# A combine stage replaced by accumulating scatters into DRAM (graph layer and top-2 expert layer, one core)

## The chip, the cores and the metric

The kernel runs on one core of a Trainium2 chip. The metric is the device time of one execution in microseconds (us). A profiled execution lists instructions per engine: PE (TensorE, with its weight loads as PEld), DVE (VectorE), ACT (ScalarE), POOL (GpSimd), SP (SyncE), and the 16 DMA engines.

## What is computed

N = 4096 rows of C = 256 channels, E = 8 experts of hidden width F = 512, two experts per row. Everything is float32. The layer norms have no weights.

```python
A = adj + eye(N); d = rsqrt(sum(A, 1)); A_hat = A * d[:, None] * d[None, :]
x = x + elu((A_hat @ layernorm(x)) @ w)                      # "x2" below
xn = layernorm(x)
logits = xn @ gate_w + gate_b
vals, idx = top_k(logits, 2); weight = softmax(vals)
y_e = relu(xn @ w1[e] + b1[e]) @ w2[e] + b2[e]               # for the two experts e of a row
x = x + sum over the two experts of weight_e * y_e
```

## The kernel before

The work is written as four blocks, one after the other; at a block's end all engines meet.

`graph_layer` streams adj in from DRAM, computes x2 block by block into the SBUF tensor `acc` (128 x 32 x 256), and stores the normalised rows `xh` to the DRAM tensor `rows` (L252 to L254: SP waits for `xh_ready` and issues one 512 KB store per block of 512 rows, eight in all). It holds `elu + 1 + x` in `acc`: the 1 of elu isn't taken off there (L520).

`route` (L699 on) finds each row's two experts and their weights `wts` on DVE (L837 to L839), sorts the 8192 (row, expert) pairs by expert into 71 tiles (`SLOTS`) of 128 and writes two index lists: `ids`, the row of `rows` that each lane of a tile reads, and `dst`, the row of the DRAM tensor `parts` that it writes (L897 to L905). Unused lanes write to 128 pad rows. SP loads the second layer's weights meanwhile (L774 to L777), and after them the biases `b1a` (L779).

`experts` takes the 71 tiles. A tile is gathered (POOL, L1024), transposed (PE, L1126), split into a high and a low part `xgr`, `xgl` (ACT L1054, DVE L1078), multiplied by w1 in three terms (PE L1115), given its bias (`h`, DVE L1074), transposed (PE L1146), passed through relu and split (`hr` ACT L1059, `hl` DVE L1094), multiplied by w2 (PE L1138), given its bias (`yo`, DVE L1089), and scattered to `parts` (POOL, L1032).

Stage q on each engine, in program order (each engine runs its own list and waits on semaphores):

- PE: first product of tile q; transposes of tile q+1's rows; second product of tile q-1; transposes of tile q's h
- ACT: `xgr` of tile q+1; `hr` of tile q
- DVE: `h` of tile q; `xgl` of tile q+1; `yo` of tile q-1; `hl` of tile q
- POOL: gathers of tiles 0 to 3 first, then for each q: scatter(q), gather(q+4). scatter(q) waits for `yo` of q and for scatter(q-1) to have landed. The gathered tiles have four buffers (RG = 4), `yo` has two

`combine` (L1152 on) loads both parts of each row (SP, L1183, 32 loads of 256 KB), multiplies the second by its weight and takes off the 1 (ACT, L1190), adds the first, weighed, to `acc` (DVE, L1202), adds the second (DVE, L1207), and stores 16 pieces of 256 KB to the output (ACT's queue, L1175).

Of the kernel before, what the change touches and what calls it, by code (L numbers as in the profile page):

```python
# [31 lines left out]
PAD_ROW = 2 * N  # L32
# [81 lines left out]
def graph_layer(nc, ctx, x, adj, adj_rows, w, gate_w, gate_b, const, rows, consts, at_const, acc, lg,  # L114
# [96 lines left out]
    rows_stored = [sem(f"rows_stored{k}") for k in range(2)]  # L211
    lg_ready = sem("lg_ready")
# [3 lines left out]
    rows_v = rows.rearrange("(b t p) c -> b p t c", t=SUB, p=P)  # L216
# [11 lines left out]
    def _(sp):  # L228
# [23 lines left out]
        def store_rows(i):  # L252
            sp.wait_ge(xh_ready, i + 1)
            sp.dma_start(rows_v[i], xh[:, i % 2, :, :]).then_inc(rows_stored[i % 2], 16)  # L254

        load_pair(0)
        for b in items:
            load_item(b)
            if b.n == 2 * SUB - 2:
                sp.dma_start(consts[:, :], const).then_inc(const_loaded, 16)  # L260
            if b.kind == PROD and b.n_prod in x_due:
# [18 lines left out]
        for k in range(2):  # L280
            sp.wait_ge(rows_stored[k], 16 * (NB // 2))

# [416 lines left out]
def route(nc, ctx, weights, b1, consts, at, lg, wts, ids, dst, tile_expert, b1a, b1_loaded):  # L699
# [25 lines left out]
    diff_ready = sem("diff_ready")  # L725
    exp_ready = sem("exp_ready")
# [10 lines left out]
    col = sb("col", [P, 8, NT])  # L737
    tot = sb("tot", [P, E, NT])
# [61 lines left out]
    def _(dve):  # L800
# [37 lines left out]
        step(dve.reciprocal(wts[:, 0, :], col[:, 4, :]))  # L838
        step(dve.tensor_tensor(wts[:, 1, :], wts[:, 0, :], col[:, 3, :], ALU.mult))  # L839
# [110 lines left out]
def experts(nc, ctx, b1a, b1_loaded, b2, rows, parts, consts, at, ids, dst, tile_expert, weights):  # L950
# [13 lines left out]
    RG = 4  # L964
    b2a = sb("b2a", [P, E, C])
    xg = sb("xg", [P, RG, C])
# [5 lines left out]
    yo = sb("yo", [P, 2, C])  # L972

# [6 lines left out]
    yo_stored = [sem(f"yo_stored{i}") for i in range(2)]  # L980
    b2_loaded = sem("b2_loaded")
    xg_turned = sem("xg_turned")
# [31 lines left out]
    @block.sync  # L1014
    def _(sp):
        sp.wait_ge(xg_loaded[0], 16)
        sp.dma_start(b2a[:, :, :], b2.rearrange("e f -> (e f)").partition_broadcast(P)).then_inc(b2_loaded, 16)

    @block.gpsimd
    def _(pool):  # L1020
        def gather(q):
            if q >= RG:
                pool.wait_ge(xg_turned, q - RG + 1)
            pool.indirect_dma_start(xg[:, q % RG, :], None, rows,  # L1024
# [18 lines left out]
        pool.wait_ge(yo_stored[0], 16 * ((SLOTS + 1) // 2))  # L1043
        pool.wait_ge(yo_stored[1], 16 * (SLOTS // 2))

    @block.scalar
    def _(act):
        def stage(q, k4, known):
# [6 lines left out]
            if not is_int(q) or 0 <= q < SLOTS:  # L1055
# [3 lines left out]
                act.activation(hr[:, k, :], ps_ht[:, k, :], ACT.Relu).then_inc(h_high, 1)  # L1059

# [3 lines left out]
    def _(dve):  # L1064
        def stage(q, k4, known):
# [10 lines left out]
            if not is_int(q) or q + 1 < SLOTS:  # L1076
                dve.wait_ge(xg_high, q + 2)
                dve.tensor_tensor(xgl[:, :], ps_xt[:, 0, 0:C], xgr[:, :].bitcast(F32),  # L1078
                                  ALU.subtract).then_inc(xg_low, 1)
            known.ahead()  # L1080
            if not is_int(q) or q >= 1:
                e = known.of(-1)
                dve.wait_ge(o_made, q)
                if is_int(q) and q == 1:
                    dve.wait_ge(b2_loaded, 16)
                if not is_int(q) or q >= 3:

                    dve.wait_ge(yo_stored[1 - k], q * 8 - (8 if k else 16))
# [63 lines left out]
def combine(nc, ctx, parts, out, acc, wts):  # L1152


    def sem(name):
        return ctx.enter_context(nc.semaphore(name))

    CT = 2
    NBATCH = NT // CT

    y = ctx.enter_context(nc.sbuf_tensor("y", [P, 2, NT, C], F32))
    y_loaded = [sem(f"y_loaded{b}") for b in range(NBATCH)]
    second = sem("second")
    first_added = sem("first_added")
    out_ready = sem("out_ready")
    out_stored = sem("out_stored")
    parts_v = parts[0:2 * N, :].rearrange("(k b t p) c -> k b p t c", k=2, t=CT, p=P)
    out_v = out.rearrange("(b t p) c -> b p t c", t=CT, p=P)

    def batch(b):  # L1170
        return slice(b * CT, (b + 1) * CT)

    def store(act, b):
        act.wait_ge(out_ready, b + 1)
        act.dma_start(out_v[b], acc[:, batch(b), :]).then_inc(out_stored, 16)  # L1175

    block = ctx.enter_context(nc.Block())

    @block.sync
    def _(sp):  # L1180
        for b in range(NBATCH):
            for k in range(2):
                sp.dma_start(y[:, k, batch(b), :], parts_v[k, b]).then_inc(y_loaded[b], 16)  # L1183

    @block.scalar
    def _(act):
        for b in range(NBATCH):
            act.wait_ge(y_loaded[b], 32)
            for t in range(b * CT, (b + 1) * CT):
                last = act.activation(y[:, 1, t, :], y[:, 1, t, :], ACT.Copy, bias=-1.0, scale=wts[:, 1, t:t + 1])  # L1190
            last.then_inc(second, 1)
            if b:
                store(act, b - 1)
        store(act, NBATCH - 1)
        act.wait_ge(out_stored, 16 * NBATCH)

    @block.vector
    def _(dve):
        for b in range(NBATCH):
            dve.wait_ge(y_loaded[b], 32)  # L1200
            for t in range(b * CT, (b + 1) * CT):
                last = dve.scalar_tensor_tensor(acc[:, t, :], y[:, 0, t, :], wts[:, 0, t:t + 1], acc[:, t, :],  # L1202
                                                ALU.mult, ALU.add)
            last.then_inc(first_added, 1)
            dve.wait_ge(first_added, b + 1)
            dve.wait_ge(second, b + 1)  # L1206
            dve.tensor_tensor(acc[:, batch(b), :], acc[:, batch(b), :], y[:, 1, batch(b), :],  # L1207
                              ALU.add).then_inc(out_ready, 1)


def graph_then_experts(nc, x, adj, adj_rows, w, gate_w, gate_b, w1, b1, w2, b2, const, out):
    at, width = const_slices()
    rows = nc.dram_tensor("rows", [N, C], F32, kind="Internal").ap()
    parts = nc.dram_tensor("parts", [2 * N + P, C], F32, kind="Internal").ap()
    with ExitStack() as whole:
# [5 lines left out]
        wts = sb(whole, "wts", [P, 2, NT])  # L1221
# [3 lines left out]
        acc = sb(whole, "acc", [P, NT, C])  # L1225
        with ExitStack() as until_combine:
            weights = Weights(nc, until_combine, w1, w2)
            with ExitStack() as ctx:
                graph_layer(nc, ctx, x, adj, adj_rows, w, gate_w, gate_b, const, rows, consts, at, acc, lg,
                            weights)  # L1230
            weights.w2r, weights.w2l = weights.tensor("w2r", KF, C), weights.tensor("w2l", KF, C)
            b1a = sb(until_combine, "b1a", [P, E, F])
            b1_loaded = until_combine.enter_context(nc.semaphore("b1_loaded"))
            with ExitStack() as ctx:  # L1234
                route(nc, ctx, weights, b1, consts, at, lg, wts, ids, dst, tile_expert, b1a, b1_loaded)
            with ExitStack() as ctx:
                experts(nc, ctx, b1a, b1_loaded, b2, rows, parts, consts, at, ids, dst, tile_expert, weights)
        with ExitStack() as ctx:
            combine(nc, ctx, parts, out, acc, wts)
# [34 lines left out]
```

## Time and profile before

| | us |
|---|---|
| median of 3 runs | 904.45 |
| lowest, highest | 903.56, 906.61 |
| the profiled execution, its own time | 902.67 |
| its span, first to last instruction | 900.9 |

| engine | busy us | share of the span |
|---|---|---|
| PE | 696.7 | 77% |
| DVE | 547.5 | 61% |
| ACT | 432.0 | 48% |
| POOL | 222.9 | 25% |

The shares are means over stages that differ: a stage's own rows say what ends last in it. In a row of a timeline, the bracket at the end is the idle time of the engine before the instruction and what ended it. Times of single instructions are given in us or ns as the view has them.

### The profile page before, as it was taken

The numbers are of one execution on the slowest core, as the hardware profiler recorded it, in microseconds if no ns is written. First come the engines' busy times: TensorE is split into PE (matmuls) and PEld (weight loads), VectorE is DVE, ScalarE is ACT, GpSimd is POOL, SyncE is SP. The second block draws the span as 40 slices with busy tenths as digits, with TensorE's granted clock in tenths as the row PEclk, the third lists the DMA queues.
The fourth block names the chain that finished last, engine by engine and source line by source line (L and its number), as shares of the span: only waits on it lengthen the run. The fifth ranks groups of instructions, "written<-read, shape, count | busy, mean of one in ns | idle before, by whom it ended". The sixth has DMA issues, their size and how long they took to land. (4 is left out here: it accounts for less than half of the span.)

```text
span 900.9 us, 12197 instructions
## 1 busy us (share of the span) xinstructions
PE 696.7 (77%) x3692; PEld 588.0 (65%) x3693; DVE 547.5 (61%) x958; ACT 432.0 (48%) x553; POOL 222.9 (25%) x229
## 2 busy tenths in 40 slices
PE   0499799989989999788788232299999999999800
PEld 0377578868867887777678121188888888888700
DVE  2445677786768675555563859655555555555546
ACT  5787778777767644444455433122222222222223
POOL 2000200050011001111121810135555555455300
PEclk9999999999999999889888555589999999999955
DMA  9999899999999953333325132322222222222169
GB/s 369 394 422 397 356 395 417 411 412 415 410 384 344 401 234 117 141 138 142 116 72 183 52 128 81 134 71 74 74 66 76 70 70 70 70 66 74 54 225 340
DMA packets 58472, 190.62 MB, mean 212 GB/s; under 512 B 6144, under 2 KB 35072, under 8 KB 41792
## 3 DMA queue, kind: packets, MB, share of 16 engines
q1 hardware_dynamic: 47264, 167.30, 47.4%
q0 software_dynamic: 6816, 18.62, 6.5%
q10 hardware_dynamic: 4352, 4.20, 1.3%
q8 instruction: 22, 0.36, 0.2%
q14 instruction: 18, 0.15, 0.0%
HBM read 172.40 MB, written 17.69 MB: 211 GB/s over the span
## 5 line engine op out<-in xcount | busy, mean ns | idle before, releaser
L593 PE MATMUL ps_prod<-w1l,w1r 128*128 128x512 f32 x344 | 139.9, 407 | 50.1 <-ACT w1l L334 36.0
L492 DVE TENSOR_TENSOR w1l<-raw,w1l 128x2048 fp32r<-128x2048 f32 x43 | 99.1, 2304 | 77.9 <-ACT w1l L334 77.8
L324 ACT ACTIVATE raw<-raw 128x2048 f32<-128x2048 f32 x64 | 122.3, 1912 | 34.5 <-DMA raw<-adj_rows_in 34.5
L595 PE MATMUL ps_prod<-w1l,w1r 128*128 128x512 f32 x344 | 138.2, 402 | 0.0
L593 PEld LDWEIGHTS ps_prod<-w1l,w1r 128*128 128x128 f32 x344 | 67.1, 195 | 67.2 <-issue 53.1
L334 ACT ACTIVATE w1l<-raw 128x2048 fp32r<-128x2048 f32 x43 | 82.1, 1910 | 50.2 <-POOL raw L289 19.9
L1059 ACT ACTIVATE hr<-ps_ht 128x512 fp32r<-128x512 f32 x71 | 42.6, 600 | 117.5 <-PE ps_ht L1146 117.5
L1032 POOL DMA_INDIRECT parts<-yo,dst x71 | 70.1, 988 | 115.6 <-DVE yo L1089 112.5
L1138 PE MATMUL ps_o<-w2r,hr 128*128 x284 | 85.6, 301 | 3.7 <-issue 2.1
L1024 POOL DMA_INDIRECT xg<-rows,ids x71 | 69.1, 973 | 70.8 <-POOLq L1234 48.1
L599 PE MATMUL ps_prod<-w1l,w1r 128*128 128x512 f32 x344 | 85.0, 389 | 0.0
L1138 PE MATMUL ps_o<-w2l,hr 128*128 x284 | 80.3, 283 | 0.0
L1138 PE MATMUL ps_o<-w2r,hl 128*128 x284 | 80.3, 283 | 0.0
L595 PEld LDWEIGHTS ps_prod<-w1l,w1r 128*128 128x128 f32 x344 | 67.2, 195 | 14.0
L599 PEld LDWEIGHTS ps_prod<-w1l,w1r 128*128 128x128 f32 x344 | 64.6, 188 | 13.5
L492 DVE TENSOR_TENSOR third<-raw,third 128x2048 fp32r<-128x2048 f32 x21 | 48.1, 2290 | 39.9 <-ACT third L334 39.9
L1054 ACT ACTIVATE xgr<-ps_xt 128x256 fp32r<-128x256 f32 x71 | 27.4, 385 | 91.9 <-PE ps_xt L1126 91.9
L593 PE MATMUL ps_prod<-third,w1r 128*128 128x512 f32 x168 | 66.3, 394 | 5.3 <-DVE acc L502 4.7
L1089 DVE TENSOR_TENSOR yo<-ps_o,b2a 128x256 f32<-128x256 f32 x71 | 30.1, 425 | 64.5 <-PE ps_o L1138 64.5
L1094 DVE SCALAR_TENSOR_TENSOR hl<-ps_ht,hr 128x512 fp32r<-128x512 f32 x71 | 49.1, 691 | 32.2 <-ACT hr L1059 32.2
L289 POOL TENSOR_TENSOR raw<-raw,consts 128x128 f32<-128x128 f32 x32 | 17.9, 591 | 192.6 <-DMA raw<-adj_in 192.6
L595 PE MATMUL ps_prod<-third,w1r 128*128 128x512 f32 x168 | 65.5, 390 | 0.0
(135 smaller groups left out, 1455.6 us busy)
## 6 DMA issues: line engine op xcount, KB each, us to landing
raw<-adj_rows_in SPq DMA_DIRECT2D x64, 1024.0 KB, 9.6
raw<-adj_in SPq DMA_DIRECT2D x64, 1024.0 KB, 9.1
y<-parts SPq DMA_DIRECT2D x32, 256.0 KB, 8.9
xs<-x_in SPq DMA_DIRECT2D x4, 1024.0 KB, 10.7
xs<-x_in SPq DMA_DIRECT2D x8, 512.0 KB, 3.9
rows<-xh SPq DMA_DIRECT2D x8, 512.0 KB, 5.3
raw<-w_in SPq DMA_DIRECT2D x8, 512.0 KB, 8.4
b1a<-w_in SPq DMA_DIRECT2D x8, 512.0 KB, 3.6
```

What stands on the lines that cost most here:

```text
L324: act.activation(whole, whole, ACT.Copy, accum_out=sum_a[:, b.tile, b.half:b.half + 1]).then_inc(summed_a, 1)
L334: act.activation(a_hi[b.n_prod % HB], raw[:, b.slot, :, :], ACT.Copy).then_inc(a_high, 1)
L492: dve.tensor_tensor(a_lo[b.n_prod % HB], raw[:, b.slot, :, :], a_hi[b.n_prod % HB].bitcast(F32), ALU.subtract).then_inc(a_low, 1)
L593: pe.matmul(out, zh[:, a, at], hi[:, a, :], start=b.first and a == 0, stop=False, skip_group_check=True)
L595: pe.matmul(out, zl[:, a, at], hi[:, a, :], start=False, stop=False, skip_group_check=True)
L599: last = pe.matmul(ps_prod[:, b.group % 2, c, :], zh[:, a, c * P:(c + 1) * P], lo[:, a, :], start=False, stop=b.last and a == SUB - 1, ski ...
L1024: pool.indirect_dma_start(xg[:, q % RG, :], None, rows, bass.IndirectOffsetOnAxis(ap=ids[:, q:q + 1].bitcast(U32), axis=0)).then_inc(xg_lo ...
L1032: pool.indirect_dma_start(parts, bass.IndirectOffsetOnAxis(ap=dst[:, q:q + 1].bitcast(U32), axis=0), yo[:, q % 2, :], None).then_inc(yo_st ...
L1059: act.activation(hr[:, k, :], ps_ht[:, k, :], ACT.Relu).then_inc(h_high, 1)
L1089: dve.tensor_tensor(yo[:, 1 - k, :], ps_o[:, 1 - k, 0:C], b2a[:, bass.ds(e, 1), :].rearrange("p e f -> p (e f)"), ALU.add).then_inc(o_read ...
L1094: dve.scalar_tensor_tensor(hl[:, k, :], ps_ht[:, k, :], 0.0, hr[:, k, :].bitcast(F32), ALU.max, ALU.subtract).then_inc(h_low, 1)
L1138: last = pe.matmul(ps_o[:, 1 - k, 0:C], lhs, rhs, start=(c == 0 and n == 0), stop=(c == KF - 1 and n == 2))
```

## The change

- The DRAM tensor `parts` (both outputs of each row) is replaced by `sums` (N + 128 rows). `graph_layer` stores x2 into it, one more 512 KB store from SP per block, and clears nothing: the pad rows are filled from the constants.
- `rows` gets two more columns: the two expert weights of each row. `route` stores them (SP, 4096 pieces of 8 bytes) after the last weight load and waits for that store before it goes on. A gather brings a row's weights along.
- `route` writes `picks`, for each lane of each tile whether it is the row's first or second expert, and `dst` is now a row of `sums`.
- `experts`: POOL takes 1 off `b2a` once. DVE makes the weight `wt` of each lane in two one-column instructions per tile (`weigh`), after `xgl`. ACT multiplies `yo` by it into `yw`, after `hr`. The scatter takes `yw`, waits for `yw_ready`, and adds to `sums` in DRAM (`compute_op=ALU.add`). `yo` no longer waits for a scatter, `yw` does.
- `combine` is gone. When all scatters have landed, SP, in the same block, copies `sums` to the output, DRAM to DRAM, in four parts of 1 MB, 8 KB pieces.

```diff
@@ store_rows in graph_layer
             sp.wait_ge(xh_ready, i + 1)
             sp.dma_start(rows_v[i], xh[:, i % 2, :, :]).then_inc(rows_stored[i % 2], 16)
+            sp.wait_ge(x2_ready, i + 1)
+            sp.dma_start(sums_v[i], acc[:, i * SUB:(i + 1) * SUB, :]).then_inc(x2_stored, 16)
...
@@ sync in route
             weights.load(sp, n, stage[n % STAGES])
+        sp.wait_ge(wts_ready, 1)
+        sp.dma_start(rows.rearrange("(t p) c -> p t c", p=P)[:, :, C:GW], wts[:, :, :]).then_inc(wts_stored, 16)
+        sp.wait_ge(wts_stored, 16)
         sp.wait_ge(weights.low_ready, Weights.COUNT)
...
@@ vector in route
         step(dve.tensor_scalar(pad[:, :], v[:, :], 0.0, None, ALU.is_lt))
-        step(dve.tensor_scalar(tf[:, :], K("row").broadcast_to([P, SLOTS]), float(PAD_ROW + P), None, ALU.add))
+        step(dve.tensor_scalar(picks[:, 1, :], v[:, :], float(N), None, ALU.is_ge))
+        step(dve.tensor_scalar(picks[:, 0, :], v[:, :], float(N), None, ALU.is_lt))
+        step(dve.tensor_scalar(v[:, :], v[:, :], 0.0, None, ALU.max))
+        step(dve.scalar_tensor_tensor(v[:, :], picks[:, 1, :], -float(N), v[:, :], ALU.mult, ALU.add))
+        step(dve.tensor_copy(ids[:, :], v[:, :]))
+        step(dve.tensor_scalar(tf[:, :], K("row").broadcast_to([P, SLOTS]), float(N), None, ALU.add))
         step(dve.tensor_tensor(tf[:, :], tf[:, :], pad[:, :], ALU.mult))
         step(dve.tensor_tensor(dst[:, :], tf[:, :], v[:, :], ALU.add))
-        step(dve.tensor_scalar(tf[:, :], v[:, :], float(N), -float(N), ALU.is_ge, ALU.mult))
-        step(dve.tensor_scalar(v[:, :], v[:, :], 0.0, None, ALU.max))
-        step(dve.tensor_tensor(ids[:, :], tf[:, :], v[:, :], ALU.add))
...
@@ sync in experts
+        sp.wait_ge(yw_added[0], 16 * ((SLOTS + 1) // 2))
+        sp.wait_ge(yw_added[1], 16 * (SLOTS // 2))
+        for b in range(OUT_PARTS):
+            each = slice(b * (N // OUT_PARTS), (b + 1) * (N // OUT_PARTS))
+            sp.dma_start(out[each, :].rearrange("(p r) c -> p (r c)", p=P),
+                         sums[each, :].rearrange("(p r) c -> p (r c)", p=P)).then_inc(out_stored, 16)
+        sp.wait_ge(out_stored, 16 * OUT_PARTS)
...
@@ gpsimd in experts
             if q >= RG:
                 pool.wait_ge(xg_turned, q - RG + 1)
+                pool.wait_ge(wt_ready, q - RG + 1)
...
         def scatter(q):
-            pool.wait_ge(o_ready, q + 1)
+            pool.wait_ge(yw_ready, q + 1)
             if q >= 1:
-                pool.wait_ge(yo_stored[1 - q % 2], 16 * ((q + 1) // 2))
-            pool.indirect_dma_start(parts,
+                pool.wait_ge(yw_added[1 - q % 2], 16 * ((q + 1) // 2))
+            pool.indirect_dma_start(sums,
                                     bass.IndirectOffsetOnAxis(ap=dst[:, q:q + 1].bitcast(U32), axis=0),
-                                    yo[:, q % 2, :], None).then_inc(yo_stored[q % 2], 16)
+                                    yw[:, q % 2, :], None, compute_op=ALU.add).then_inc(yw_added[q % 2], 16)
...
+        pool.wait_ge(b2_loaded, 16)
+        pool.tensor_scalar(b2a[:, :, :], b2a[:, :, :], -1.0, None, ALU.add).then_inc(b2_lowered, 1)
         for q in range(SLOTS):
             scatter(q)
             if q + RG < SLOTS:
                 gather(q + RG)
...
@@ scalar in experts, after hr
+            if not is_int(q) or q >= 1:
+                act.wait_ge(o_ready, q)
+                act.wait_ge(wt_ready, q)
+                if not is_int(q) or q >= 3:
+                    act.wait_ge(yw_added[1 - k], q * 8 - (8 if k else 16))
+                g = (k4 - 1) % RG
+                act.activation(yw[:, 1 - k, :], yo[:, 1 - k, :], ACT.Copy, scale=wt[:, g:g + 1]
+                               ).then_inc(yw_ready, 1)
...
@@ vector in experts, after xgl
+                weigh(q + 1, (k4 + 1) % RG)
...
+        def weigh(n, g):
+
+            dve.wait_ge(xg_loaded[g], n * 4 + (16 - 4 * g))
+            if not is_int(n) or n >= RG:
+                dve.wait_ge(yw_ready, n - RG + 1)
+            dve.tensor_tensor(wt_first[:, n_parity(g):n_parity(g) + 1], xg[:, g, C + 1:GW], picks_at(1, n), ALU.mult
+                              ).then_inc(wt_first_made, 1)
+            dve.wait_ge(wt_first_made, n + 1)
+            dve.scalar_tensor_tensor(wt[:, g:g + 1], xg[:, g, C:C + 1], picks_at(0, n),
+                                     wt_first[:, n_parity(g):n_parity(g) + 1], ALU.mult, ALU.add
+                                     ).then_inc(wt_ready, 1)
```

## Rows read from the trace of the kernel before

**Rows 1.** Stages: from:to, us; busy us of PE, PEld, DVE, ACT, POOL; clock, DMA, GB/s

```profile
100.00:200.00 100.00, 93.55 (x402) 75.76 (x401) 80.36 (x141) 75.90 (x69) 21.83 (x24) 0.98 0.98 397
...
440.00:480.00 40.00, 35.56 (x196) 31.34 (x195) 20.42 (x50) 18.62 (x35) 9.56 (x7) 0.91 0.34 118
...
600.00:850.00 250.00, 243.52 (x1603) 212.73 (x1601) 143.09 (x266) 65.60 (x133) 129.25 (x132) 1.00 0.22 70
...
862.40:898.30 35.90, 0.00 (x0) 0.00 (x0) 24.90 (x48) 14.51 (x32) 0.00 (x0) 0.50 1.01 344
```

**Rows 2.** POOL's timeline, expert loop: start us, length us, engine, line

```profile
702.23 0.99 POOL L1032 DMA_INDIRECT parts<-yo,dst  x1 [1.34 <-DVE yo L1089]
703.52 0.97 POOL L1024 DMA_INDIRECT xg<-rows,ids  x1 [0.30 <-PE ps_xt L1126]
705.83 0.99 POOL L1032 DMA_INDIRECT parts<-yo,dst  x1 [1.34 <-DVE yo L1089]
```

**Rows 3.** PE's timeline in the same stage, first instruction of each part

```profile
704.71 0.60 PE L1146 MATMUL ps_ht<-consts,h 128*128 128x128 f32 x4
...
706.54 0.38 PE L1126 MATMUL ps_xt<-consts,xg 128*128 128x128 f32 x2
706.80 0.35 PE L1138 MATMUL ps_o<-w2r,hr 128*128 x1
```

**Rows 4.** DVE's and ACT's timelines in the same stage

```profile
703.87 0.41 DVE L1078 TENSOR_TENSOR xgl<-ps_xt,xgr 128x256 fp32r<-128x256 f32 x1
705.12 0.42 DVE L1089 TENSOR_TENSOR yo<-ps_o,b2a 128x256 f32<-128x256 f32 x1 [0.84 <-PE ps_o L1138]
...
705.34 0.60 ACT L1059 ACTIVATE hr<-ps_ht 128x512 fp32r<-128x512 f32 x1 [1.60 <-PE ps_ht L1146]
```

**Rows 5.** DMA issues of POOL, all: count, median us from issue to landing

```profile
xg<-rows,ids POOLq DMA_INDIRECT x71, 2.8
parts<-yo,dst POOLq DMA_INDIRECT x71, 2.4
```

**Rows 6.** Waits, 600 to 850 us: us in total, times, longest us

```profile
PEld ps_xt L1126 <- DMA xg<-rows,ids: 8.0, 11, 1.4
```

**Rows 7.** Timeline of the end: last scatter, all loads, last store

```profile
856.26 0.97 POOL L1032 DMA_INDIRECT parts<-yo,dst  x1 [2.63 <-DVE yo L1089]
862.37 26.05 SPq L1183 DMA_DIRECT2D y<-parts  x32
...
898.31 0.38 ACTq L1175 DMA_DIRECT2D out<-acc  x1
```

**Rows 8.** The combine's scaled copy: duration ns min/median/max, first and last start

```profile
L1190 ACT ACTIVATE y<-y,wts x32: 492/500/510, 865.9 to 897.0; 128x256 f32<-128x256 f32 x32
```

**Rows 9.** DVE beside POOL's tensor_tensor (timeline), and POOL's tensor_scalar (ns)

```profile
501.75 0.17 DVE L446 TENSOR_SCALAR rs<-rsi 128x4 int32<-128x4 int32 x1
501.79 18.46 POOL L696 TENSOR_TENSOR w1l<-raw,w1r 128x1024 fp32r<-128x1024 f32 x8 [3.67 <-ACT w1r L691]
...
504.20 2.29 DVE L449 SCALAR_TENSOR_TENSOR rs<-rs 128x4 f32<-128x4 f32 x1
...
L295 POOL TENSOR_SCALAR xs<-xs,rstd,nmr x32: 552/556/2587, 12.5 to 273.1; 128x256 f32<-128x256 f32 x32
```

**Rows 10.** The loop's start: b2a's load and landing (median us), first hl

```profile
582.83 0.34 SPq L1017 DMA_DIRECT2D b2a<-b_in  x1
...
590.17 0.69 DVE L1094 SCALAR_TENSOR_TENSOR hl<-ps_ht,hr 128x512 fp32r<-128x512 f32 x1 [1.38 <-ACT hr L1059]
...
b2a<-b_in SPq DMA_DIRECT2D x1, 1024.0 KB, 4.9
```

**Rows 11.** Last weight loads on SP, first gather (timelines); packets from 858 to 901 us

```profile
531.00 27.20 SPq L686 DMA_DIRECT2D b1a<-w_in  x8
...
579.79 1.17 POOL L1024 DMA_INDIRECT xg<-rows,ids  x1 [48.10 <-POOLq L1234]
...
DMA packets 13084, 12.64 MB, mean 294 GB/s; under 512 B 784, under 2 KB 13072, under 8 KB 13082
```

More of the change, by code:

```diff
@@ L31 @@
 SLOTS = 2 * NT + E - 1
-PAD_ROW = 2 * N
+GW = C + 2
 FAR = 3.0e38
@@ L111, in step, with graph_layer @@
         self.eng.wait_ge(self.sem, self.n)
-def graph_layer(nc, ctx, x, adj, adj_rows, w, gate_w, gate_b, const, rows, consts, at_const, acc, lg,
+def graph_layer(nc, ctx, x, adj, adj_rows, w, gate_w, gate_b, const, rows, sums_out, consts, at_const, acc, lg,
                 weights):
@@ L215, in graph_layer @@
     x_block = x.rearrange("(b t p) c -> b p t c", t=SUB, p=P)
-    rows_v = rows.rearrange("(b t p) c -> b p t c", t=SUB, p=P)
+    rows_v = rows[:, 0:C].rearrange("(b t p) c -> b p t c", t=SUB, p=P)
+    sums_v = sums_out[0:N, :].rearrange("(b t p) c -> b p t c", t=SUB, p=P)
     adj_rows_v = adj_rows.rearrange("(n p) (h j) -> n h p j", p=P, h=2)
@@ L281, in _ @@
             sp.wait_ge(rows_stored[k], 16 * (NB // 2))
+        sp.wait_ge(x2_stored, 16 * NB)
+        sp.wait_ge(pads_stored, 16)
     @block.gpsimd
@@ L696, in low_part, with route @@
         eng.tensor_tensor(low, buffer, high.bitcast(F32), ALU.subtract).then_inc(self.low_ready, 1)
-def route(nc, ctx, weights, b1, consts, at, lg, wts, ids, dst, tile_expert, b1a, b1_loaded):
+def route(nc, ctx, weights, b1, consts, at, lg, rows, picks, ids, dst, tile_expert, b1a, b1_loaded):
     def sb(name, shape, dt=F32):
@@ L725, in route @@
     diff_ready = sem("diff_ready")
+    wts_ready = sem("wts_ready")
+    wts_stored = sem("wts_stored")
     exp_ready = sem("exp_ready")
@@ L837, in _ @@
         step(dve.tensor_scalar(col[:, 4, :], col[:, 3, :], 1.0, None, ALU.add))
-        step(dve.reciprocal(wts[:, 0, :], col[:, 4, :]))
-        step(dve.tensor_tensor(wts[:, 1, :], wts[:, 0, :], col[:, 3, :], ALU.mult))
+        step(dve.reciprocal(wts[:, :, 0], col[:, 4, :]))
+        dve.tensor_tensor(wts[:, :, 1], wts[:, :, 0], col[:, 3, :], ALU.mult).then_inc(wts_ready, 1)
         dve.wait_ge(counts_ready, 1)
@@ L947, in ahead, with experts @@
             self.of(1)
-def experts(nc, ctx, b1a, b1_loaded, b2, rows, parts, consts, at, ids, dst, tile_expert, weights):
+def experts(nc, ctx, b1a, b1_loaded, b2, rows, sums, out, consts, at, picks, ids, dst, tile_expert, weights):
     def sb(name, shape, dt=F32):
@@ L964, in experts @@
     RG = 4
+    OUT_PARTS = 4
     b2a = sb("b2a", [P, E, C])
-    xg = sb("xg", [P, RG, C])
+    xg = sb("xg", [P, RG, GW])
+    wt = sb("wt", [P, RG])
+    wt_first = sb("wt_first", [P, 2])
     xgr = sb("xgr", [P, C], F32R)
@@ L979, in experts @@
     xg_loaded = [sem(f"xg_loaded{i}") for i in range(RG)]
-    yo_stored = [sem(f"yo_stored{i}") for i in range(2)]
+    yw_added = [sem(f"yw_added{i}") for i in range(2)]
+    wt_first_made = sem("wt_first_made")
+    wt_ready = sem("wt_ready")
+    yw_ready = sem("yw_ready")
+    out_stored = sem("out_stored")
     b2_loaded = sem("b2_loaded")
+    b2_lowered = sem("b2_lowered")
     xg_turned = sem("xg_turned")
@@ L1064, in _, with n_parity, picks_at @@
     def _(dve):
+        def weigh(n, g):
[8 more added lines that the diff above has]
+                                     ).then_inc(wt_ready, 1)
+        def n_parity(g):
+            return g % 2
+        def picks_at(k, n):
+            return picks[:, k, bass.ds(n, 1)] if not is_int(n) else picks[:, k, n:n + 1]
         def stage(q, k4, known):
@@ L1149, in _ @@
         stages(pe, stage)
[L1152 to L1208, printed above, removed]
@@ L1211, in graph_then_experts @@
 def graph_then_experts(nc, x, adj, adj_rows, w, gate_w, gate_b, w1, b1, w2, b2, const, out):
     at, width = const_slices()
-    rows = nc.dram_tensor("rows", [N, C], F32, kind="Internal").ap()
-    parts = nc.dram_tensor("parts", [2 * N + P, C], F32, kind="Internal").ap()
+    rows = nc.dram_tensor("rows", [N, GW], F32, kind="Internal").ap()
+    sums = nc.dram_tensor("sums", [N + P, C], F32, kind="Internal").ap()
     with ExitStack() as whole:
@@ L1224, in graph_then_experts @@
         tile_expert = sb(whole, "tile_expert", [P, SLOTS], I32)
[L1225 to L1237, printed above, removed]
-        with ExitStack() as ctx:
-            combine(nc, ctx, parts, out, acc, wts)
+        weights = Weights(nc, whole, w1, w2)
+        with ExitStack() as ctx:
+            acc = sb(ctx, "acc", [P, NT, C])
+            graph_layer(nc, ctx, x, adj, adj_rows, w, gate_w, gate_b, const, rows, sums, consts, at, acc, lg,
+                        weights)
+        weights.w2r, weights.w2l = weights.tensor("w2r", KF, C), weights.tensor("w2l", KF, C)
+        b1a = sb(whole, "b1a", [P, E, F])
+        b1_loaded = whole.enter_context(nc.semaphore("b1_loaded"))
+        with ExitStack() as ctx:
+            route(nc, ctx, weights, b1, consts, at, lg, rows, picks, ids, dst, tile_expert, b1a, b1_loaded)
+        with ExitStack() as ctx:
+            experts(nc, ctx, b1a, b1_loaded, b2, rows, sums, out, consts, at, picks, ids, dst, tile_expert, weights)
 def constants():
```

13 lines of the change are left out of this document (8 added, 5 removed).

## The prediction, made before the changed kernel was timed

> **What bounds the kernel now.** I read the stages first [rows 1]: columns to 480 us (DMA and TensorE), the routing stretch, then, up to 856 us, the expert loop, and a last stretch from 862 to 898 us. In the loop TensorE is busy 243.52 of 250 us at a granted clock of 1.00, and DMA is at 0.22. In the last stretch TensorE does nothing and the DMA engines are at 1.01: the combine is pure transfer, 12.6 MB (two 4.19 MB halves of `parts` in, 4.19 MB out) at 344 GB/s. The change removes that stretch and puts its work into the loop, so the question is how much room a loop stage has.
>
> A stage is 3.60 us. TensorE's order is the transposes of the next tile (706.54), the second product of the last one (706.80), the transposes of h (704.71 in the stage before, so 708.31 here), the next first product [rows 3]. It looks bound by TensorE alone. But POOL's order matters too [rows 2]: scatter(q) at 702.23, gather(q+4) at 703.52, next scatter at 705.83. Four buffers suggest that a gather runs far ahead; it doesn't. gather(q+4) is queued behind scatter(q), which waits for yo(q), and tile q's output is made while tile q+1 is in its first product. The gather at 703.52 feeds the transposes at 706.54, two stages after the second product that released it. It lands 2.8 us after issue [rows 5], so only some 0.1 to 0.2 us are left, and TensorE already waited for it 11 times between 600 and 850 us, 8.0 us in all [rows 6].
>
> That closed chain, over two stages: transposes of x to transposes of h 708.31 - 706.54 = 1.77; to yo 705.12 - 704.71 = 0.41 [rows 3, 4]; yo's start to the scatter 705.83 - 705.12 = 0.71; scatter to gather 1.29 [rows 2]; gather to transposes 2.85 (landing 2.8 and a handoff) to 3.02 (as observed). Sum 7.03 to 7.20, against 2 x 3.60 = 7.20. TensorE and this chain are level.
>
> **The loop, where the change adds.** The scatter now waits for yw, a scaled copy that ScalarE makes of yo. ScalarE's order puts it behind hr: hr starts at 705.34 and ends at 705.94 [rows 4], so yw starts at about 705.98, lasts 0.50 (the nearest row, the combine's scaled copy of the same size [rows 8]), and with the 0.29 us that lie now between yo's end (705.54) and the scatter it releases POOL at 706.77. That is 0.94 later than 705.83. Nothing behind the scatter on POOL can pass it: the gather moves by 0.94 too. The chain becomes 7.97 to 8.14, a stage 3.99 to 4.07 instead of 3.60. Issue of an accumulating scatter isn't in the trace: between the plain 0.99 and twice that (one more source per row), so 0 to 0.5 more per stage; no gain is possible, since it does all that the plain one does. I take a value near the plain row, and +0.45 per stage in all. 67 gathers (tiles 4 to 70) feed such stages: 67 x 0.45 = +30.2 us. The occasional late gathers of [rows 6] stay on top, as they are now.
>
> What of the loop costs nothing: DVE's two one-column instructions per tile, about 0.2 each as in [rows 9], lie in the 0.84 us that DVE idles before yo [rows 4]; without that cover they would cost 0.4 per stage. The 8 more bytes per gathered row: under 1%. ScalarE's wait for an earlier scatter (two tiles back) is over two stages old.
>
> **The accumulating scatter's landing.** POOL waits for scatter(q) to land before scatter(q+1). Plain: 2.4 us [rows 5]. With the old rows read first: not below 2.4, and at most a read and then a write one after the other, 2.8 + 2.4 = 5.2. If both sources are read side by side: 2.4, plus 0.4 by which a gather (which reads DRAM) is slower than a scatter, plus 0.33 for as much data again (131 KB at 397 GB/s [rows 1]), plus something for issue: 3.4. I take that. It decides from 3.9 us up, where landing and a handoff of 0.15 pass the new stage of 4.05.
>
> **The tail, where it takes away.** Now: last scatter at 856.26, span's end at 900.9 [rows 7], 44.6 us. After: yw on top, with a handoff, 0.29 + 0.50 = 0.8; landing 3.4; SP, waiting in the same block, goes on in 0.1 (the block change that lies before 862.37 goes). The copy `sums` to `out` is 4.19 MB from DRAM to DRAM, which no row shows. Lower bound: each byte once, at the load rate of 397 GB/s: 10.6 us. Upper: each byte counted as a read and a write, at the combine's 344 GB/s: 24.4. I take read and write counted both at 397 GB/s, 21.1, because the combine, the only stretch that mixes both directions, is nearer to it than a pure load. Plus 1.9 fixed: the last store, issued at 898.31, took 2.6 to the end, of which its 262 KB are 0.7. So 0.8 + 3.4 + 0.1 + 23.0 = 27.3, and the gain is 17.3 us (27.8 with the copy at 10.6, 14.0 with it at 24.4).
> The Trainium skill ("DMA: Bandwidth & Descriptors", Latency and other measured facts) gives 207 to 214 GB/s per direction for copies between DRAM tensors whose rows don't lie at a large power of two apart. By that the copy is 19.6 us and the sum 1.5 lower.
>
> **The start of the loop.** POOL now subtracts 1 from b2a (128x2048) before the first scatter. b2a lands at 582.83 + 4.9 = 587.7 [rows 10]; a 128x256 tensor_scalar on POOL takes 0.55 undisturbed [rows 9], so at most 8 x 0.55 = 4.4, to 592. While POOL ran a tensor_tensor, DVE's four-column instructions with SBUF inputs took 2.29 instead of 0.17, one per POOL instruction [rows 9]. DVE's weight step of tile 1 comes about 588.8 and has SBUF inputs only: it is held to 592, and hl(0), now at 590.17, comes some 2 us later: +2.0 (0 to 4).
>
> **Route and graph.** Two more dependent DVE steps before the first gather: 2 x 0.2 = +0.4. The store of the weights is 4096 pieces of 8 bytes. The combine's 13084 packets in 35.9 us over 16 engines are 44 ns each [rows 1, 11], so 256 per engine take 11.3 us, or 22.5 if a piece costs twice. SP can issue it at 558.2 (531.00 + 27.20) and the first gather follows the routing at 579.8, all [rows 11]: covered by 20 us, 0 to +2, I take 0. The eight stores of x2 (0.52 MB, 1.3 us each) fall where DMA is at 0.34 [rows 1]: 0, 1.3 if the last is late.
>
> **Sum.** 900.9 - 17.3 + 30.2 + 2.0 + 0.4 = 916.2 of span. The profiled execution took 902.67, 1.8 outside its span: 918.0. The median 904.45 lies 1.8 above the profiled one: **919.8 us**.
>
> **Rivals.**
> A: the accumulating scatter sets the pace (lands after more than 3.9 us). For it: it must read DRAM and then write it, and 0.5 us more than I take are enough. Against it: a gather's read of DRAM costs only 0.4 more than a scatter's read of SBUF [rows 5]. At 4.4 us the stage is 4.55, 67 x 0.95 = 63.7 instead of 30.2: 953; at 5.2 it is 1007. Chance 0.23.
> B, on the other side: the gather's lateness isn't felt. The price of the loop is then 0 and the time 919.8 - 30.2 = 889.6, 879 with a copy at the lower bound. It decides if gather to transposes can shrink from 2.85 to about 2.1, so that the 0.94 is absorbed, or if tiles are fed another way than I read. Against it: the 11 waits of [rows 6] show no reserve. Chance 0.15.
> C: DVE's weight step is held by POOL's issue of gather and scatter, as it was by POOL's tensor_tensor [rows 9]. It would then end up to 0.7 late, yo with it, and yw by 0.1 to 0.4, 0.05 to 0.2 per stage: 923 to 933. The Trainium skill ("SBUF — State Buffer", Who interferes with whom) has a DVE instruction with two SBUF inputs held up only by a GpSimd instruction that reads SBUF. By that rule C costs nothing if the issue of an indirect DMA only writes there, while the 2.0 of the start stands; its row above agrees, and no row shows such a DVE instruction beside an indirect DMA. Chance 0.10.
> D: the forecast but the copy at its lower bound: 909; with the loop at its lower end (67 x 0.39 = 26.1) 905. Chance 0.10.
> The forecast itself has 0.42.
>
> **How the numbers follow.** A measurement here tells 0.3% (2.7 us) from no change. Slower than 907.2: forecast 0.42, A 0.23, C 0.10 and 0.03 of D (909), 0.78. Within: the rest of D, 0.07. Faster than 901.7: B, 0.15. The range leaves out most of B and the upper half of A: 897 to 955. A clock below 1.00 in a loop that is 89% busy (the stretch from 440 us, 89% busy, had 0.91 [rows 1]) would add 0.09 per stage, 6 us, inside it.
>
> **What would show it.** TensorE waits before the transposes of x for `xg` about 0.4 us in nearly every stage; scatters are some 4.05 us apart; each starts 0.3 after yw. If instead POOL waits for the earlier scatter's landing, A is right; if scatters stay 3.6 apart, B. The copy shows as four transfers, 21 us from first issue to the end if my bound is right, 12 if D is. hl(0) 2 us late shows the start. A landing over 3.9 us or a stage that stays at 3.6 makes the prediction wrong.

## The result, and the profile after

The changed kernel takes 955.1 us (median, 954.1 to 956.5) against 904.0 for the kernel before, timed beside it: ratio 1.056, interval 1.053 to 1.059, slower. The forecast was 919.8, with a range that ended at 955.0. The sign was right, the size wrong by 35 us. The profiled execution took 955.92 with a span of 954.1, 53.2 more than the 900.9 of before.

The stages first, with the columns of [rows 1]:

```profile
100.00:200.00 100.00, 93.66 (x407) 75.80 (x407) 79.73 (x141) 75.15 (x69) 21.65 (x24) 1.00 0.98 394
440.00:480.00 40.00, 28.89 (x146) 26.10 (x147) 21.31 (x43) 19.74 (x33) 9.04 (x6) 0.77 0.27 93
620.00:880.00 260.00, 208.89 (x1344) 173.74 (x1344) 140.75 (x337) 83.02 (x168) 144.53 (x112) 1.00 0.36 57
939.10:954.00 14.90, 0.00 (x0) 0.00 (x0) 0.00 (x0) 0.00 (x0) 0.00 (x0) 0.50 0.82 282
```

The first stage is as it was. From 440 to 480 us TensorE and the DMA engines do less than before, at a clock of 0.77 for 0.91: a first sign of a loss there, no more, for the later kernel is at another point of its work in that window. In the loop TensorE is busy 208.89 of 260 us, 80% where it was 97%, at the same clock of 1.00. The clock plays no part there; TensorE waits. For what, the waits of 620 to 880 us say (us in total, times, longest), to be read against [rows 6]:

```profile
PEld ps_xt L1186 <- DMA xg<-rows,ids: 71.8, 54, 2.5
POOL sums L1065 <- DMA sums<-yw,dst: 69.5, 41, 2.3
...
POOL sums L1065 <- ACT yw L1099: 29.3, 15, 2.5
```

TensorE waits for gathered rows, as forecast, but 1.3 us a time and not 0.4. POOL waits, ahead of 41 scatters of 56, for the landing of the scatter before, which the forecast had only as rival A. Ahead of the other 15 it waits for yw, so the gather's chain of the forecast is not far behind the landings. The DMA issues (count, median us to landing), answering to [rows 5]:

```profile
xg<-rows,ids POOLq DMA_INDIRECT x71, 2.8
sums<-yw,dst POOLq DMA_INDIRECT x71, 3.8
...
out<-sums SPq DMA_DIRECT2D x4, 9.8
```

and the page's group of the scatter (busy us, mean ns of one, idle time ahead of it and what ended most of it):

```profile
L1065 POOL DMA_INDIRECT sums<-yw,dst x71 | 113.1, 1593 | 129.0 <-DMA sums<-yw,dst 90.5
```

The adding scatter occupies POOL for 1.59 us (before 0.99) and lands after 3.8 (before 2.4). The chain that ended last, in a stretch of the loop (start us, length us, what), is made of such landings and the way to the next scatter:

```profile
699.67 3.74 DMA sums<-yw,dst
703.41 0.02 issue
703.43 0.02 POOLq L1064
703.45 0.52 issue
703.97 0.02 POOLq L1056
703.98 0.19 issue
704.18 3.86 DMA sums<-yw,dst
```

The landing takes 3.74, then 0.77 pass on POOL from the landing to the next scatter: 4.51. Over the whole loop (first scatter 609.9, last 935.3, 70 steps) a tile takes 325.4 / 70 = 4.65 us, where it took 262.5 / 70 = 3.75. These are means: before, most steps are 3.60 and a few last up to 5.07.

Four marks cut the span: the last logits, the first gather, the first scatter and the last. Of after:

```profile
543.03 0.42 DVE L576 TENSOR_TENSOR lg<-ps_gate,gb 128x256 f32<-128x256 f32 x1 [9.38 <-PE ps_gate L640]
...
593.25 1.18 POOL L1057 DMA_INDIRECT xg<-rows,ids  x1 [48.66 <-POOLq L1234]
...
L1065 POOL DMA_INDIRECT sums<-yw,dst x71: 1547/1594/1647, 609.9 to 935.3; - x71
```

and of before, whose last logits start at:

```profile
530.05 0.42 DVE L568 TENSOR_TENSOR lg<-ps_gate,gb 128x256 f32<-128x256 f32 x1 [9.38 <-PE ps_gate L632]
```

| part | before, us | after, us | difference | forecast |
|---|---|---|---|---|
| start to the last logits | 530.05 | 543.03 | +13.0 | 0 |
| to the first gather | 49.7 | 50.2 | +0.5 | +0.4 |
| to the first scatter | 14.0 | 16.7 | +2.7 | +2.0 |
| to the last scatter | 262.5 | 325.4 | +62.9 | +30.2 |
| to the end | 44.6 | 18.8 | -25.8 | -17.3 |
| sum | 900.9 | 954.1 | +53.2 | +15.3 |

### The profile page after: what moved, and what is told of

It is laid out like the page before. It is cut to its first block and busy times, and to the rows that moved or that the text cites. A ratio compares the mean times of both kernels' runs of the same rounds, so it can differ in the third digit from the quotient of the medians.

```text
span 954.1 us, 12738 instructions
## 1 busy us (share of the span) xinstructions
PE 701.9 (74%) x3692; PEld 580.2 (61%) x3693; DVE 551.5 (58%) x1054; ACT 452.2 (47%) x592; POOL 272.8 (29%) x230
## 5 line engine op out<-in xcount | busy, mean ns | idle before, releaser
L1065 POOL DMA_INDIRECT sums<-yw,dst x71 | 113.1, 1593 | 129.0 <-DMA sums<-yw,dst 90.5
L1186 PE MATMUL ps_xt<-consts,xg 128*128 128x128 f32 x142 | 31.3, 303 | 66.0 <-DMA xg<-rows,ids 65.5
L297 POOL TENSOR_TENSOR raw<-raw,consts 128x128 f32<-128x128 f32 x32 | 17.7, 586 | 200.8 <-DMA raw<-adj_in 200.8
L1186 PEld LDWEIGHTS ps_xt<-consts,xg 128*128 128x128 f32 x142 | 15.0, 143 | 95.1 <-DMA xg<-rows,ids 94.2
L601 PE MATMUL ps_prod<-third,w1r 128*128 128x512 f32 x168 | 67.3, 401 | 6.8 <-DVE acc L510 6.1
L1137 DVE TENSOR_TENSOR xgl<-ps_xt,xgr 128x256 fp32r<-128x256 f32 x71 | 30.1, 424 | 67.2 <-ACT xgr L1087 66.7
## 6 DMA issues: line engine op xcount, KB each, us to landing
xs<-x_in SPq DMA_DIRECT2D x4, 1024.0 KB, 10.5
```

The costliest lines, as they stand in the source:

```text
L601: pe.matmul(out, zh[:, a, at], hi[:, a, :], start=b.first and a == 0, stop=False, skip_group_check=True)
L1065: pool.indirect_dma_start(sums, bass.IndirectOffsetOnAxis(ap=dst[:, q:q + 1].bitcast(U32), axis=0), yw[:, q % 2, :], None, compute_op=ALU. ...
L1186: last = pe.transpose(ps_xt[:, 0, c * P:(c + 1) * P], xg[:, g, c * P:(c + 1) * P], ident)
```

## The experiments

Theory 1 is the forecast's: the gather sits behind a scatter that waits for yw, with an issue near the plain one's 0.99. Theory 2 is rival A: the accumulating scatter's landing sets the pace. Each time stands beside a kernel before of 904.0 to 905.7 us on the same chip. A time without a ratio is that of one execution, and single executions of the kernel before lay between 901.2 and 906.6.

**A storing scatter in place of the adding one.** The result then lacks the sums; all else stays.

```diff
-  yw[:, q % 2, :], None, compute_op=ALU.add).then_inc(yw_added[q % 2], 16)
+  yw[:, q % 2, :], None).then_inc(yw_added[q % 2], 16)
```

> The changed kernel with the scatters storing instead of adding (the rows of sums are overwritten by the weighed expert tile, so the sum over experts and x2 is left out of the output). Theory 1, POOL's order: the gather is queued behind a scatter that now waits for yw, so the chain over two stages is 7.97 to 8.14 us with the plain issue of 0.99 us, and a stage 4.0 to 4.1 us: the 70 stages from the first to the last scatter take 280 to 290 us instead of 325.4, in all 915 to 922 us. Theory 2, only the landing of the accumulating scatter: with a plain landing of 2.4 us nothing is left of the loss, the stretch is that of the kernel before, 262.5 us, in all about 892 us.

917.88 us. The loop runs from 608.8 to 898.3, 4.14 a tile. The chain shows POOL no longer going on as soon as the scatter lands:

```profile
701.84 2.43 DMA sums<-yw,dst
704.26 0.02 issue
704.29 0.02 POOLq L1064
704.31 1.37 issue
705.67 0.02 POOLq L1056
705.69 0.22 issue
705.91 2.43 DMA sums<-yw,dst
```

From the landing to the next scatter it is 0.02 + 0.02 + 1.37 + 0.02 + 0.22 = 1.65, not 0.77, and the waits (620 to 880 us) name yw:

```profile
POOL sums L1065 <- ACT yw L1099: 109.9, 60, 3.1
```

So the loop's 62.9 splits: 289.5 - 262.5 = 27.0 us come from weighing before the scatter (forecast 30.2, or 26.1 at its lower end), and 325.4 - 289.5 = 35.9 from the scatter being an adding one. This is a split in one order; the next runs show that the two do not simply add.

**The gather ahead of the scatter.** gather(q+4) is issued before scatter(q), so that it no longer waits for yw(q).

```diff
-            scatter(q)
             if q + RG < SLOTS:
                 gather(q + RG)
+            scatter(q)
```

> The changed kernel with POOL issuing gather(q+4) ahead of scatter(q) instead of behind it; nothing is left out. Theory 1, POOL's order alone: the chain is cut and a stage falls to TensorE's 3.6 us, 255 us from the first to the last scatter, in all about 885 us. Theory 2, the landing of the accumulating scatter sets the pace (3.8 us and 0.75 to the next issue): stages stay at 4.55 to 4.6 us, 320 us for the stretch, in all about 950 us, and TensorE waits for h or o instead of xg.

955.2 us, loop 325.5: no gain at all. Whatever the gather waited for, something else holds the same 4.65. Under theory 1 this edit would have given back the 27 us and more. Theory 2 has the size right, but not that TensorE would wait for h or o: it still waits for gathered rows (620 to 880 us):

```profile
PEld ps_xt L1186 <- DMA xg<-rows,ids: 64.8, 50, 2.7
```

and ScalarE's yw waits for the DMA, in the tail for instance

```profile
929.32 0.51 ACT L1099 ACTIVATE yw<-yo,wt 128x256 f32<-128x256 f32 x1 [3.99 <-DMA sums<-yw,dst]
```

Both are the same chain seen from behind. yw has two buffers, so yw(q) waits for scatter(q-2) to land. This is the last yw (tile 70); it starts when the scatter issued at 925.45 (tile 68) lands, while scatters 69 and 70 are still to come, at 929.95 and 934.45. With scatters as the slowest part POOL falls a tile behind, and gathers, yw and TensorE all queue up behind it.

**The same move in the kernel before.**

```diff
-            scatter(q)
             if q + RG < SLOTS:
                 gather(q + RG)
+            scatter(q)
```

> The kernel before with POOL issuing gather(q+4) ahead of scatter(q). If the chain through POOL was level with TensorE, as I read it, the waits of TensorE for xg (8.0 us from 600 to 850 us) go and the time falls by 6 to 10 us, to about 896 us. If the gather had reserve, nothing changes: 904 us.

900.11 us, less of a gain than the 6 to 10 expected. Timed again, over six executions:

> The kernel before with gather(q+4) ahead of scatter(q), the same as the single look that took 900.1, now timed to see what the gather's place alone is worth there: 898 to 901, ratio 0.994 to 0.998, since the 8.0 us of waits for xg are all that it can give. If it is worth more (below 890), the combined version owes its gain to the gather's place and not to the changed combine.

899.84, against 904.78 beside it: ratio 0.993 (0.991 to 0.995), some 5 us and clear of noise, just outside the expected 0.994 to 0.998. TensorE's waits for xg are no longer among the waits listed, and the loop is 258 us (596.1 to 853.9; 599.1 to 857.2 in the second profile) for 262.5. The reading of [rows 2 to 6], that gathers run level with TensorE there, holds, and 4.5 us of the loop was all it cost.

**The stores of x2 alone.** The kernel before with eight stores of `acc` to a DRAM tensor that nothing reads, placed as the change places them.

```diff
             sp.dma_start(rows_v[i], xh[:, i % 2, :, :]).then_inc(rows_stored[i % 2], 16)
+            sp.wait_ge(x2_ready, i + 1)
+            sp.dma_start(sums_v[i], acc[:, i * SUB:(i + 1) * SUB, :]).then_inc(x2_stored, 16)
```

> The kernel before with one part of the change alone: the eight stores of x2 (512 KB each) into a DRAM tensor that nothing reads, on SP right behind the stores of the normalised rows. If these stores are what made the graph stage 13 us longer, routing starts 10 to 13 us later than before and the time is 914 to 917 us. If it was the longer row pitch of rows or the run, 904 to 906 us.

912.28 us, 8 us above the 904.0 beside it and a little below the 914 expected, with the last logits at 539.71, 9.7 later than before: most of the graph stage's 13.0 comes from these stores.

**The stores of x2 behind the next block's loads.** The changed kernel; each store waits on SP's queue until the next block's two adj loads are issued.

```diff
             sp.dma_start(rows_v[i], xh[:, i % 2, :, :]).then_inc(rows_stored[i % 2], 16)
+
+        def store_x2(i):
             sp.wait_ge(x2_ready, i + 1)
             sp.dma_start(sums_v[i], acc[:, i * SUB:(i + 1) * SUB, :]).then_inc(x2_stored, 16)
...
             if b.n_prod >= LEAD and b.last:
+                if b.i >= 4:
+                    store_x2(b.i - 4)
                 load_again(b.i)
```

> The changed kernel, with each store of x2 moved on SP's queue: it stands behind the next block's two adjacency loads instead of ahead of them. The theory of the graph stage: the 13.0 us come from these stores delaying the loads queued behind them (1.6 us per block), so the last logits instruction, at 543.03 now and 530.05 in the kernel before, comes at 531 to 535, and the time is 944 to 948. The rival, that the 4.19 MB more of stores cost DMA time wherever they stand: it stays at 540 or later, and the time above 952.

950.66 us, last logits at 535.13, 7.9 earlier. The mark is 0.1 above its forecast, the total 2.7 above the upper end. SP's timeline shows what the place changes. The changed kernel:

```profile
426.73 0.51 SPq L257 DMA_DIRECT2D rows<-xh  x1
427.28 0.51 SPq L259 DMA_DIRECT2D sums<-acc  x1
427.83 2.92 SPq L246 DMA_DIRECT2D raw<-adj_in  x2
```

and with the stores moved:

```profile
422.46 0.51 SPq L257 DMA_DIRECT2D rows<-xh  x1
423.01 1.97 SPq L246 DMA_DIRECT2D raw<-adj_in  x2
425.02 0.49 SPq L261 DMA_DIRECT2D sums<-acc  x1
```

Moved, the pair of loads is handed over 0.55 earlier relative to the store of rows, and in 1.97 instead of 2.92 us. A mean DMA share of a third does not tell what stands in line at one moment. What the loads do to TensorE shows in the one wait of this stage that grew, ahead of the second product's matmuls, for `ml` from DVE. The kernel before and the changed one (busy us, mean ns; idle us before them and what ended it):

```profile
L613 PE MATMUL ps_out<-wr,mh 128*128 128x256 f32 x64 | 24.6, 385 | 26.6 <-DVE ml L514 26.5
...
L621 PE MATMUL ps_out<-wr,mh 128*128 128x256 f32 x64 | 24.2, 378 | 37.1 <-DVE ml L522 37.0
```

It is 33.6 with the stores alone and 30.7 with them moved. The matmuls themselves took no longer, so a lower clock is not the loss. Further up, POOL's waits for the adj loads are 192.6 to 194.4 us in the three kernels without the stores, 196.5 to 200.8 in the seven with them in the change's place, and 193.2 to 195.5 in the three with them moved. How the delay goes from the loads to `ml` was not followed step by step. How much belongs to the stores is uncertain by the spread of the mark itself: three profiles of kernels without them have the last logits at 530.05, 533.01 and 535.37 (the latter two are the gather's move in the kernel before), while seven with them in the change's place lie between 539.71 and 543.03, and three with them moved between 533.88 and 536.68. The means are 532.8, 541.5 and 535.2. So of the 13.0 some 9 us are the change, and the rest is an early profile of before and a late one of after. The kernel before with the stores alone lies 6.9 above the first mean, so up to 2 of the 9 can belong to other parts of the change, the longer rows of `rows` for one; no run parts them.

**No wait for the landing, but at an expert's first tile.** Tiles of one expert hold different rows, so their adding scatters can be in flight together. A table `border` (1 at an expert's first tile) is made in the routing; POOL waits for yw alone, and ScalarE waits for the last scatter before yw of a border tile.

```diff
-            if q >= 1:
-                pool.wait_ge(yw_added[1 - q % 2], 16 * ((q + 1) // 2))
...
+                new = act.value_load(border[0:1, bass.ds(q - 1, 1)], min_val=0, max_val=1)
...
+                    act.wait_ge(yw_added[k], q * 8 - (24 if k else 16) + new * 16)
```

> The changed kernel, with POOL's wait for the last scatter's landing taken off every scatter; instead ScalarE waits for it before yw of the first tile of each expert only (tiles of one expert hold different tokens, so their adding scatters touch different rows). Two scatters are then in flight. Theory L (landing of 3.75 to 3.9 plus a handoff of 0.73 sets the pace): the stage falls from 4.65 to what the gather behind the scatter allows, (7.03 to 7.20 + 0.94 + 0.60 for the longer issue) / 2 = 4.29 to 4.37, some 67 x 0.3 = 20 us: 934 to 940. Theory Q (adding scatters are worked off one after the other by the queue, with or without the wait): the stage stays at 4.5 to 4.65, the time at 950 or above, and a landing grows beyond 4.5 us.

945.06 us, loop 608.3 to 923.7 = 315.4. POOL no longer waits for landings. Between borders a step has the forecast size: four scatters

```profile
703.10 1.59 POOL L1069 DMA_INDIRECT sums<-yw,dst  x1 [1.27 <-ACT yw L1107]
...
707.76 1.59 POOL L1069 DMA_INDIRECT sums<-yw,dst  x1 [1.77 <-ACT yw L1107]
...
711.76 1.60 POOL L1069 DMA_INDIRECT sums<-yw,dst  x1 [1.10 <-ACT yw L1107]
...
716.45 1.59 POOL L1069 DMA_INDIRECT sums<-yw,dst  x1 [1.80 <-ACT yw L1107]
```

are 8.66 and 8.69 apart over two stages, inside the 8.57 to 8.74 of theory 1's chain with the longer issue. The mean over the loop is 4.51, though, and the total 5 above the expected range. At 4.34 a step the loop would take 70 x 4.34 = 303.8, so 11.6 us are steps longer than the common one. The borders are not shown to be the cause: the kernel before, which has no such wait, has 262.5 - 70 x 3.60 = 10.5 us of the same kind. What these longer steps are stayed open; the expectation had set a common step against a mean.

**Both: the wait at borders only, and the gather ahead.**

> As the run with the wait at the borders of experts alone, and gather(q+4) issued ahead of scatter(q). Theory L: neither landing nor gather is on the chain; POOL is busy 1.59 + 0.30 + 1.00 + 0.27 = 3.2 us per tile, TensorE bounds at 3.6, and each of the some 7 borders costs 0.51 + 0.27 + 3.8 - 3.6 = 1.0: 899 to 906. Theory Q: 948 or above, as with the gather first alone (955.2).

893.78 us, 5 below the expected range; loop 608.9 to 872.7 = 263.8, 3.77 a tile: the pace of the kernel before. TensorE no longer waits for gathers; from 620 to 860 us it is busy 98% of the time:

```profile
620.00:860.00 240.00, 234.56 (x1538) 205.11 (x1539) 156.11 (x388) 95.28 (x193) 166.42 (x129) 1.00 0.46 71
```

The seven borders show in that stretch as ScalarE's waits for a landing:

```profile
ACT yw L1107 <- DMA sums<-yw,dst: 8.7, 7, 1.5
```

That is 1.2 us a time, against the 1.0 expected for each border. The four kernels make a table (first to last scatter, us):

| | gather behind the scatter | gather ahead |
|---|---|---|
| wait for every landing | 325.4 | 325.5 |
| wait at borders only | 315.4 | 263.8 |

Taking away either chain alone gives 10.0 or nothing; both together give 61.6. That there are two chains, each of which holds the loop when the other is gone, is settled by this, and so is that adding scatters are not worked off at 4.5 us each when POOL does not wait: they follow each other at 3.77.

**Half a row per descriptor.** 512 bytes of each row are scattered. They go to half row number `dst` of `sums`, so the kernel leaves out the other half and puts the first one elsewhere; the number of rows and their order stay.

```diff
-            pool.indirect_dma_start(sums,
+            pool.indirect_dma_start(sums.rearrange("n (h c) -> (n h) c", h=2),
...
-                                    yw[:, q % 2, :], None, compute_op=ALU.add)
+                                    yw[:, q % 2, 0:C // 2], None, compute_op=ALU.add)
```

> The changed kernel with half of each row scattered (512 bytes instead of 1024, 128 rows as before; the other half of the result is left out). It asks what makes up the adding scatter's 1.59 us of issue and 3.8 of landing. If they go by rows (descriptors): issue 1.55 to 1.6, landing 3.5 or more, stage above 4.4, 940 to 955. If they go by bytes: landing 3.0 or less, and the stage falls to what the gather behind the scatter allows, 4.3 to 4.4, 930 to 940.

942.4 us. Issue 1.59, as with whole rows; landing 3.3, between the two forecasts:

```profile
sums<-yw,dst POOLq DMA_INDIRECT x71, 3.3
...
  ACT yw L1099: 99.9, 60
  DMA sums<-yw,dst: 17.0, 11
```

The two lines at the end of the fence are what POOL waited for ahead of its scatters (us, times). Waits for landings fell from 90.5 to 17.0 us: half a microsecond less of landing hands the pace to the gather's chain, at (921.5 - 609.2) / 70 = 4.46 a tile. So the bytes do not set the issue (1.59 with half of them), and they set a part of the landing. That the issue goes by the number of rows fits, but no run changed that number.

**All of it, and the subtraction on ScalarE.** The version with borders and gather ahead, with the stores of x2 moved as well:

> The last run with the stores of x2 behind the adjacency loads as well: the two gains should add. Theory L and the theory of the graph stage together: 887 to 896, faster than the kernel before (904.0), whose combine of 44.6 us it replaces by a tail of 18.8. If either theory is wrong, above 900.

886.59 us, ratio 0.981 (0.977 to 0.984), at the lower end of the forecast. The loop is 262.6, the last logits come at 533.88, the tail is 19.7. Then b2a's subtraction goes from POOL to ScalarE, behind hr(0):

```diff
-        pool.tensor_scalar(b2a[:, :, :], b2a[:, :, :], -1.0, None, ALU.add).then_inc(b2_lowered, 1)
...
+                if is_int(q) and q == 0:
+                    act.wait_ge(b2_loaded, 16)
+                    act.activation(b2a[:, :, :], b2a[:, :, :], ACT.Copy, bias=-1.0).then_inc(b2_lowered, 1)
```

> The combined version with the subtraction of 1 from b2a done by ScalarE behind hr(0) instead of by POOL ahead of the first scatter. Theory of the start (POOL's 5.39 us of b2a hold DVE's weight step, 3.55 instead of 0.22 us, and the first scatter): first gather to first scatter falls from 16.7 to 14 to 15, the long weight step is gone, and the time is 884 to 886, 1 to 3 below the combined version's 886.6. The rival, that the first scatter waits for b2a's landing whoever subtracts: 16.5 or more, and 886 to 888.

884.99 us, ratio 0.978 (0.976 to 0.980). With POOL subtracting, DVE's weight step beside it is held; the changed kernel has

```profile
602.13 5.39 POOL L1073 TENSOR_SCALAR b2a<-b2a 128x2048 f32<-128x2048 f32 x1 [3.91 <-DMA b2a<-b_in]
...
602.25 3.55 DVE L1114 SCALAR_TENSOR_TENSOR wt<-xg,picks,wt_first 128x1 f32<-128x1 f32 x1
```

and on ScalarE it takes 1.91, with all weight steps at 0.22:

```profile
597.50 1.91 ACT L1107 ACTIVATE b2a<-b2a 128x2048 f32<-128x2048 f32 x1
```

First gather to first scatter goes from 17.7 (584.7 to 602.4) to 14.8 (587.5 to 602.3), as the theory has it and against its rival's 16.5 or more. The medians differ by 1.6 in its direction, but the two intervals overlap, so the total alone would not show it.

This version is faster than both kernels, by 2.2% against the one before. About 5 of its 20 us against the kernel before can be had there by the gather's place alone, as timed above; the rest, 885.0 against 899.8, is the changed combine's own, once the loop does not pay for it.

## Why the prediction was wrong

**What bounds the kernel before** was read right: TensorE and the gather's chain are level (moving the gather there: 4.5 us), and weighing in front of the scatter costs 27.0 against the 26.1 to 30.2 forecast.

**The step that failed is the pair "I take a value near the plain row" and "3.4. I take that"**, the issue and the landing of the adding scatter. Measured: 1.59 of issue (the bounds were 0.99 and about twice that; the upper half was right) and 3.8 of landing. With the landing came a third, unnoticed term: the "handoff of 0.15" (from the landing to the start of what waits for it). POOL needed 0.77 from a landing to the next scatter. So the wait that ends last was the wrong one: "It decides from 3.9 us up" put POOL's wait for the landing behind the gather's chain, and in 41 of 56 steps it came last. The point from which landing decides, said to be 3.9, hangs on that handoff: with 0.77 it is 4.05 - 0.77 = 3.3, which even the 3.4 taken would have passed, and with the measured issue (stage 4.33) it is 3.6. The run with half rows, landing after 3.3, is below that, and POOL hardly waits for landings there. Rival A had the mechanism and the price of the loop (63.7 for 62.9), for a landing of 4.4 with 0.15, which is 3.8 with 0.75. That its total of 953 came near 955.1 is partly luck: it too had nothing for the graph stage and the copy too slow. It had 0.23, too little, because its condition was tested with a guessed handoff that no row showed. From yo's end to the scatter it was 0.29, and once in the loop the trace of the kernel before has the wait itself:

```profile
653.29 0.99 POOL L1032 DMA_INDIRECT parts<-yo,dst  x1 [1.33 <-DVE yo L1089]
...
658.36 0.99 POOL L1032 DMA_INDIRECT parts<-yo,dst  x1 [2.80 <-DMA parts<-yo,dst]
```

The scatter of 653.29 took 4.3 to land, at 657.6, and the next started 0.77 later. The kernel before with the gather moved has more of them, three steps of 3.21 or 3.20 in a row with landings of 2.43 (801.25, 804.46, 807.67, 810.87). So 0.77 is not a trait of the adding scatter; it could have been read before the forecast.

Had the landing been fast, the longer issue alone would still have passed through the gather's chain, 0.30 a stage: 27.0 + 67 x 0.30 = 47 us, not 30. The run with the wait at borders has 315.4 - 262.5 = 52.9, borders and longer steps included.

**The graph stage, 0 forecast, +13.0 seen**, some 7 to 9 of it the stores. "DMA is at 0.34" was taken for room. What counted was the queue's order: each store stood right ahead of two loads of 1 MB, and TensorE's wait for `ml` grew from 26.5 to 37.0 us. The forecast asked how busy the engines were and not what is next on SP.

**The tail**: 0.8 + 3.4 + 0.1 + 23.0 were forecast. The copy came nearer the lower bound (rival D, 12.5 with the fixed part): from the first issue at 939.06 to the end 15.0, with about 3.8 for the landing ahead of it, 18.8 in all. The 0.8 of yw lies ahead of the last scatter here. 4.19 MB in 14.9 us are the 282 GB/s of the stage's row, each byte counted once; each counted twice is 563, beyond the 397 taken as the limit for both together. That was the mistake, 8 us. The Trainium skill ("DMA: Bandwidth & Descriptors", Latency and other measured facts) with 207 to 214 GB/s per direction was also too slow: this copy, with its fixed part, reached 282.

**The start**: +2.7 for +2.0, by the mechanism named: DVE's weight step is held for 3.55. The sizes in it were off, though: the subtraction took 5.39 for "at most" 4.4, and the step was let go at 605.8, 1.7 before the subtraction's end. **The route**: +0.5 for +0.4; the store of the weights was covered. Rival B is refuted by the changed kernel, rival C is not seen: the weight steps take 0.15 and 0.22 in the loop, also beside indirect DMAs.

Errors partly cancelled: +32.7 in the loop, +13.0 in the graph stage, +0.8 elsewhere, -8.5 in the tail: 38 us of span.

## What to carry to other kernels

An adding scatter is not its storing twin with more bytes: here its issue, its landing and the way from the landing to the next instruction were three terms, each to be costed, and where scatters are serialised by a wait, it is their sum that has to be compared with the stage. Look in the trace for one wait of the kind, even if it comes once, before guessing a handoff. Before believing in one chain, look for a second of nearly the same length: an edit that removes one alone can show nothing, though both are real. And serialise only what collides: here seven borders instead of 70 tiles.

## What the runs showed of the hardware

The indirect DMA that adds into DRAM held POOL 1.59 us for 128 rows, of 1024 or of 512 bytes, against 0.99 for one that stores; it landed after 3.8 or 3.3 us against 2.4. Without the wait for every landing they followed each other 3.77 apart, 56 of 70 steps under 3.75, while at the borders of that run ScalarE could go on only 3.8 to 4.2 after the issue: so most were issued before the last had landed. From a landing to the next scatter POOL took 0.77, adding or storing, but 0.27 from the end of ScalarE's copy. The chain's rows say where it goes: of the 0.77, 0.52 lie between the wait for the landing (L1064) and the next wait on POOL's queue (L1056). With the storing scatter that next wait ends at 705.69, 0.06 after yw, which suggests that there the 0.52 passes while POOL waits for yw. No run tested this by turning the two waits around. A copy between DRAM tensors moved 4.19 MB in 14.9 us, fixed costs included.
